# Transformer layer on eight cores: four gate/up groups moved ahead of the ranks, bf16 copies of sixteen shared weight units, earlier wqk loads

## The diff under test

Gate/up groups 0 to 3 of slice 0 are issued one per turn of the output loop's last four turns, ahead of `ranks`; ScalarE's silus and VectorE's products follow the same order. Shared units 8 to 23 are first copied to DRAM as bf16 during attention (five copies per head pair instead of three), and loaded from there by SyncE's queue instead of GpSimd's. A `wqk` load is issued one head pair earlier and waits for the pair whose buffer it takes. The places of slice 0's products in `act` change (`act_at`).

```diff
-CAST_AT = [(fc, p) for fc in range(FC) for p in (5, 14, 26)]
+NSHB = NUN - NSHA
+CAST_AT = [(fc, p) for fc in range(FC) for p in (5, 14, 17, 26, 29)]
+NEARLY = 4
+def act_at(kind, k, ic):
+    if kind == "e":
+        return ic * CAP
+    return (ic + IC // 2) % IC * 512 if k == 0 else IC * CAP + ic * 256
...
 def cast(e, r):
-            e.dma_start(wbf_h.ap()[r], wrt_h.ap()[E8 - 1, r]).then_inc(d_cast, 16)
+            if r < NSHB:
+                e.dma_start(wsb_h.ap()[r], wsh_h.ap()[NSHA + r]).then_inc(d_cs, 16)
+            else:
+                e.dma_start(wbf_h.ap()[r - NSHB], wrt_h.ap()[E8 - 1, r - NSHB]
+                            ).then_inc(d_cast, 16)
 def load_sh(e, u):
-            e.dma_start(shw[u][:], wsh_h.ap()[u]).then_inc(ld_sh[u], 16)
+            e.dma_start(shw[u][:], wsh_h.ap()[u] if u < NSHA
+                        else wsb_h.ap()[u - NSHA]).then_inc(ld_sh[u], 16)
...
 # sync, behind the stores of the residual sums
+                e.wait_ge(d_cs, 16 * NSHB)
+                e.wait_ge(p_wo, NB)
+                for u in range(NSHA, 20):
+                    load_sh(e, u)
                 for i in range(4):
                     e.wait_ge(st_xw[i], 16 * (NB // 4))
+                e.wait_ge(a_nx, 2 * NB)
+                for u in range(20, NUN):
+                    load_sh(e, u)
...
 # tensor
 def gate_up(kind, k, ic):
                     if q >= 2:
                         e.wait_ge(v_act, q - 1)
+                    else:
+                        e.wait_ge(v_x2, NB - 1 + q)
...
                 for t in range(NB + 4):
                     if t < NB:
                         project_o(t)
                     if 3 <= t < NB + 3:
                         turn_h2(t - 3)
                     if t >= 4:
                         logits(t - 4)
+                    if t >= NB:
+                        gate_up("s", 0, t - NB)
                 ranks()
-                for ic in range(IC):
+                for ic in range(NEARLY, IC):
                     gate_up("s", 0, ic)
...
 # scalar
                 for t in range(NB + 3):
                     if t >= 3:
                         keep_h2T(t - 3)
+                    if t >= NB:
+                        silus("s", 0, [t - NB])
...
-                silus("s", 0)
+                silus("s", 0, range(NEARLY - 1, IC))
...
 # vector
+                products("s", 0, range(NEARLY - 1))
                 e.wait_ge(p_lg, NB)
...
+                products("s", 0, [NEARLY - 1])
                 e.wait_ge(p_rk, 1)
...
-                products("s", 0)
+                products("s", 0, range(NEARLY, IC))
...
 # gpsimd, at the start of each head pair
-                        if 1 <= fc and fc + 1 < FC:
-                            e.wait_ge(p_u, 8 * fc)
-                            load_qk(fc + 1)
+                        if fc + 2 < FC:
+                            e.wait_ge(p_u, 8 * (fc + 1))
+                            load_qk(fc + 2)
...
-                e.wait_ge(p_wo, NB)
-                for u in range(NSHA, IC):
-                    load_sh(e, u)
...
-                for u in range(IC, 20):
-                    load_sh(e, u)
-
-                for i in range(4):
-                    e.wait_ge(st_xw[i], 16 * (NB // 4))
-                e.wait_ge(a_nx, 2 * NB)
-                for u in range(20, NUN):
-                    load_sh(e, u)
```

More of the change, by code:

```diff
@@ L47 @@
 CAST0 = (E8 - 1) * NUN
-CAST_AT = [(fc, p) for fc in range(FC) for p in (5, 14, 26)]
-assert len(CAST_AT) == NUN
+NSHB = NUN - NSHA
+CAST_AT = [(fc, p) for fc in range(FC) for p in (5, 14, 17, 26, 29)]
+assert len(CAST_AT) == NSHB + NUN
 def diag_of(i):
@@ L116, in build_nc @@
     wbf_h = nc.dram_tensor("wbf", [NUN, 128, UNIT], BF16, kind="Internal")
+    wsb_h = nc.dram_tensor("wsb", [NSHB, 128, UNIT], BF16, kind="Internal")
     h2_h = nc.dram_tensor("h2", [S, D], BF16, kind="Internal")
@@ L254, in build_nc @@
         ld_x = [sem(f"ld_x{i}") for i in range(NXT)]
-        d_cast = sem("d_cast")
+        d_cast, d_cs = sem("d_cast"), sem("d_cs")
         ld_wv = sem("ld_wv")
@@ L318, in cast @@
         def cast(e, r):
-            e.dma_start(wbf_h.ap()[r], wrt_h.ap()[E8 - 1, r]
-                        ).then_inc(d_cast, 16)
+            if r < NSHB:
+                e.dma_start(wsb_h.ap()[r], wsh_h.ap()[NSHA + r]
+                            ).then_inc(d_cs, 16)
+            else:
+                e.dma_start(wbf_h.ap()[r - NSHB], wrt_h.ap()[E8 - 1, r - NSHB]
+                            ).then_inc(d_cast, 16)
         def load_sh(e, u):
-            e.dma_start(shw[u][:], wsh_h.ap()[u]).then_inc(ld_sh[u], 16)
+            e.dma_start(shw[u][:], wsh_h.ap()[u] if u < NSHA
+                        else wsb_h.ap()[u - NSHA]).then_inc(ld_sh[u], 16)
         def turned(sc):
@@ L659, in logits @@
                     mm.then_inc(p_lg, 1)
[L661 to L667, removed]
                 def gate_up(kind, k, ic):
@@ L735, in down @@
                                 e.wait_ge(ld_sh[IC + ic // 2], 16)
-                            n = 512 if k == 0 else 256
-                            o = (0 if k == 0 else IC * CAP) + ic * n + b * 128
                         else:
@@ L743, in down @@
                                           16 * (m // NRING + 1))
-                            o = ic * CAP + b * 128
+                        o = act_at(kind, k, ic) + b * 128
                         for hf in range(2):
@@ L770, in ranks @@
                     mm.then_inc(p_rk, 1)
+                for t in range(NB + 4):
+                    if t < NB:
+                        project_o(t)
+                    if 3 <= t < NB + 3:
+                        turn_h2(t - 3)
+                    if t >= 4:
+                        logits(t - 4)
+                    if t >= NB:
+                        gate_up("s", 0, t - NB)
                 ranks()
-                for ic in range(IC):
+                for ic in range(NEARLY, IC):
                     gate_up("s", 0, ic)
@@ L919, in keep_h2T, with silus @@
                            ).then_inc(a_T, 1)
+                def silus(kind, k, ics=range(IC)):
+                    n = CAP if kind == "e" else (512 if k == 0 else 256)
+                    for ic in ics:
+                        q = GU0[kind, k] + ic
+                        e.wait_ge(p_g, q + 1)
+                        if q >= 2:
+                            e.wait_ge(v_act, q - 1)
+                        e.activation(sil[q % 2][:, 0:n], S2[q % 2][:, 0:n],
+                                     AF.Silu).then_inc(a_sl, 1)
                 e.wait_ge(p_pv, NST)
@@ L931, in _ @@
                              ).then_inc(a_th, 1)
[L933 to L941, removed]
                 def keep_rows(ex):
@@ L1157, in over_e, with products @@
                     return ap.unsqueeze(2).broadcast_to([128, NB, E8])
+                def products(kind, k, ics=range(IC)):
+                    n = CAP if kind == "e" else (512 if k == 0 else 256)
+                    for ic in ics:
+                        q = GU0[kind, k] + ic
+                        e.wait_ge(a_sl, q + 1)
+                        e.wait_ge(p_up, q + 1)
+                        if q == IC // 2:
+                            e.wait_ge(g_h, 2 * NB)
+                        o = act_at(kind, k, ic)
+                        e.tensor_mul(act[:, o:o + n], sil[q % 2][:, 0:n],
+                                     S2[q % 2][:, 512:512 + n]
+                                     ).then_inc(v_act, 1)
+                products("s", 0, range(NEARLY - 1))
                 e.wait_ge(p_lg, NB)
@@ L1226, in scale_rows @@
                                             ).then_inc(v_xs, 1)
[L1228 to L1238, removed]
                 def add_y(kind, k, b):
```

## What the kernel has to compute

```python
h = layernorm(x) * (1 + ca) + sa
x = x + ga * attention(h)                 # 16 heads of 64, causal, S = 2048, D = 1024
h = layernorm(x) * (1 + cb) + sb
logits = h @ gate_w                       # 8 experts, top 1
score  = sigmoid(max(logits)); e = argmax(logits)
shared = (silu(h @ sh_gate) * (h @ sh_up)) @ sh_down          # I = 2048
routed = (silu(xs @ rt_gate[e]) * (xs @ rt_up[e])) @ rt_down[e]   # xs = h * score
x = x + gb * (shared + routed)
```

## The kernel as it stood

| | before |
|---|---|
| time, median of 3 runs | 1492.58 us (1490.86 to 1503.54) |
| profiled execution: time / span of the slowest core | 1495.36 / 1493.8 us |
| busy PE / PEld / DVE / ACT / POOL | 1377.8 / 718.2 / 571.4 / 539.9 / 388.0 us |
| chain that ended last | PE 73%, DMA 10%, DVE 5%, ACT 5%, issue 4% |
| Q/K projection (L508), idle before it | 3.5 us, on DMA wqk<-wqk |
| loads of shared units (shw<-wsh) | 24, median 13.4 us from issue to landing |
| loads of bf16 copies (ring<-wbf) | 24, median 6.6 us |
| copies made during attention (wbf<-wrt) | 24, median 5.8 us |

### Its profile

The page is one execution under the profiler, slowest core; times in us unless marked ns, Lnnn a source line. Parts: engine busy times, 40 slices in busy tenths (PEclk is TensorE's granted clock), DMA queues, the critical chain, the costliest instruction groups (busy, mean ns, idle before and its releaser), DMA issues.

```text
span 1493.8 us, 23836 instructions; the slowest of 8 cores (1471.6 to 1493.8 us)
## 1 busy us (share of the span) xinstructions
PE 1377.8 (92%) x8080; PEld 718.2 (48%) x8080; DVE 571.4 (38%) x974; ACT 539.9 (36%) x799; POOL 388.0 (26%) x540
## 2 busy tenths in 40 slices
PE   4499999999998887699989999999999999999996
PEld 3244323333332244344647557567566576486463
DVE  6453566656433388113222132232232232332322
ACT  0575878778777756110111202202111111111010
POOL 2452222222221256621231230221121221212221
PEclk9999999999999999799989999999999999999999
DMA  9830565564343397998968968967977788679682
GB/s 288 205 103 15 140 142 119 150 156 113 72 71 85 67 285 262 153 161 168 174 133 186 172 148 171 179 161 154 194 177 151 168 188 144 166 168 166 154 283 101
DMA packets 67427, 235.09 MB, mean 157 GB/s; under 512 B 12000, under 2 KB 12016, under 8 KB 66928
## 3 DMA queue, kind: packets, MB, share of 16 engines
q0 software_dynamic: 43088, 155.25, 54.6%
q1 hardware_dynamic: 19616, 65.73, 13.6%
q10 hardware_dynamic: 4608, 12.58, 2.5%
HBM read 327.88 MB, written 46.19 MB: 250 GB/s over the span
## 4 chain that ended last, share of the span: by engine, by line
PE 73%; DMA 10%; DVE 5%; ACT 5%; issue 4%; another core or an unknown queue 1%; POOL 1%; DVEq 0%; ACTq 0%; POOLq 0%; SPq 0%
PE S L700 35%; PE z L747 9%; PE ut L747 8%; PE ut L508 6%; PE S L567 5%; PE z L591 4%; PE z L596 3%; ACT PT L894 2%; DMA xw<-x 2%; DMA xt<-x 2%; DMA wqk<-wqk 1%; DMA y<-XR,il_s 1%; DMA wm<-wmod 1%; PE S L526 1%; ACT xn L832 1%
## 5 line engine op out<-in xcount | busy, mean ns | idle before, releaser
L700 PE MATMUL S<-XgT,ring 128*128 128x384 bf16 x2048 | 334.3, 326 | 6.5 <-DVE act L1235 2.9
L940 ACT ACTIVATE sil<-S 128x384 f32<-128x384 f32 (+2 forms) x240 | 109.2, 456 | 633.8 <-PE S L700 583.4
L1235 DVE TENSOR_TENSOR act<-sil,S 128x384 bf16<-128x384 f32 (+2 forms) x240 | 122.2, 510 | 422.8 <-PE S L700 390.8
L700 PEld LDWEIGHTS S<-XgT,ring 128*128 128x128 bf16 x2048 | 200.2, 98 | 138.9 <-issue 7.5
L700 PE MATMUL S<-Hb,shw 128*128 128x256 bf16 (+1 forms) x1792 | 231.1, 291 | 7.7 <-DVE act L1235 4.8
L894 ACT ACTIVATE PT<-S 128x1024 bf16<-128x1024 f32 x224 | 212.9, 1029 | 47.5 <-PE S L567 46.9
L700 PEld LDWEIGHTS S<-Hb,shw 128*128 128x128 bf16 x1792 | 175.7, 98 | 62.9 <-issue 18.1
L315 POOL DMA_DIRECT2D ring<-wrt x168 | 89.8, 538 | 393.5 <-PE S L700 337.7
L1349 POOL TENSOR_SCALAR_AFFINE_SELECT PT<-PT 128x256 bf16<-128x256 bf16 x128 | 67.8, 538 | 269.8 <-ACT PT L894 218.4
L567 PE MATMUL S<-Qb,Kb 64*128 64x512 bf16 (+3 forms) x640 | 115.0, 353 | 14.5 <-ACT PT L894 11.9
L508 PE MATMUL ut<-Hb,wqk 128*128 128x512 bf16 x512 | 122.5, 384 | 3.5 <-DMA wqk<-wqk 3.5
(11 more groups left out here) (111 smaller groups left out, 1274.0 us busy)
## 6 DMA issues: line engine op xcount, KB each, us to landing
ring<-wrt POOLq DMA_DIRECT2D x168, 512.0 KB, 6.9
wm<-wmod SPq DMA_DIRECT2D x32, 512.0 KB, 6.2
wbf<-wrt POOLq DMA_DIRECT2D x24, 512.0 KB, 5.8
shw<-wsh POOLq DMA_DIRECT2D x24, 512.0 KB, 13.4
ring<-wbf POOLq DMA_DIRECT2D x24, 512.0 KB, 6.6
wf<-wmod SPq DMA_DIRECT2D x16, 512.0 KB, 10.5
xt<-x ACTq DMA_DIRECT2D x16, 512.0 KB, 10.1
xw<-x SPq DMA_DIRECT2D x16, 512.0 KB, 5.6
```

The costliest lines, as they stand in the source:

```text
L700: mm = e.matmul(out, w[:, m * 1024 + dc * 128: m * 1024 + (dc + 1) * 128], rhs, start=(dc == 0), stop=(dc == DC - 1), skip_group_check=True)
L940: e.activation(sil[q % 2][:, 0:n], S2[q % 2][:, 0:n], AF.Silu).then_inc(a_sl, 1)
L1235: e.tensor_mul(act[:, a0 + ic * n:a0 + (ic + 1) * n], sil[q % 2][:, 0:n], S2[q % 2][:, 512:512 + n]).then_inc(v_act, 1)
```

## On the chip

Change in run time: +1.1%.

The changed kernel takes 1512.13 us (median of 4 runs, 1509.25 to 1534.17) against 1492.67 us before (median of 4, 1490.86 to 1503.54): 1.0109 times as long, 95% interval 1.0073 to 1.0144. It is slower by about 1%. The profiled execution took 1509.25 us, with a slowest span of 1507.7 us (core 7) against 1493.8 us.

A forecast was written before the change was run, and what follows sets the result against it. The prediction took TensorE's serial chain at the seam to be on the path, the experts behind keeping TensorE 100% busy. Gains of 11.5 + 4.5 + 0.5, about 16 us, gave 1477 us, range 1467 to 1488 us.

The forecast's parts named there:

- The mechanism at the seam: Between output projection and slice 0 of the shared layer: four gate/up groups fill TensorE's holes of 1.41 to 3.22 us.
- The step that failed: In attention: sixteen more casting copies fall where the DMA share is 0.3 to 0.65 and cost nothing.
- The masks behind the wqk loads: In attention: GpSimd waits at each pair's start for TensorE's last unit, masks after that; 0.6 us for five pairs, 3 us.
- The saving: In attention: wqk loads issued a pair ahead save 3.5 us of waits.
- The early groups: Before the ranks: group 0 starts at about 591.7 us, four groups end by 609 to 610 us; gain 11 to 12 us.
- The standstill of ScalarE: At the shared layer: ScalarE stands still 15.1 us; sixteen units loaded as bf16 win back half of 9 us, 4 to 5 us.
- The slower side: Stall on the router's chain or last transposes, and masks over 1 us a pair: about 1500 us; chance 0.07.

## Looking back

### Why the prediction was wrong

The forecast was 1477 us, faster; the kernel takes 1512 us, 1.1% more than before. The mechanism at the seam was right, though not all of its gain came; the sum failed in attention, where the added copies were priced at nothing.

**The main cause: the sixteen added copies delay loads of attention that are consumed just in time.** The step that failed said that sixteen more casting copies "fall where the DMA share is 0.3 to 0.65 and cost nothing". They cost about 21 us on the slowest core: TensorE's wait for the accumulators of the value products rose from 2.4 to 23.5 us, because VectorE, which empties them, waited 25.5 us (before 3.9) for tiles of the modulation matrix, 512 KB each. Added alone to the kernel before, the copies made it 1.0144 times as long, with 24.3 us of that wait on the slowest core (3.1 to 24.3 over the cores); moved to the last three head pairs, where no such tile is loaded, they left 0.6 to 4.2 us of it; moved ahead of attention, they made one wait of 33.1 us and 1533.63 us. The mean DMA share of a stage hid this. What mattered was how long the slowest 512 KB loads of SyncE take that are issued beside copies (a median of 8.5 us before and of 18.7 us changed in the worst 30 us, while the median of all 32 stayed at 6 us) and that VectorE has three buffers for them.

The Trainium skill, page "DMA: Bandwidth & Descriptors", section "Issuing engines are not separate DMA queues", says that DMAs started by different engines run on the same 16 DMA engines and interleave; its section "Queues, rings and completion order" says that an engine takes turns between queues by the packet. The traces agree with the interleaving: with all sixteen copies issued ahead of attention, SyncE's queue was not stopped, but 228 of its packets shared 55 us with 596 of GpSimd's queue, and those took 93.7% of the engines' time, an estimated 1.4 us a packet (0.937 x 55 x 16 / 596). Turns by the packet would give little time to a queue whose packets are short beside such ones; that the turns were equal is not shown by these counts.

**The masks behind the wqk loads: right in kind, mis-sized.** The early weight loads of the Q/K projection make GpSimd wait, at the start of a head pair, for TensorE's last projection unit (eight matmuls) before it lays the next masks. The prediction priced five such waits at 0.6 us, 3 us. They are 1.64 us each: TensorE's waits for masks went from 2.4 to 10.6 us on every core. One of them, TensorE and GpSimd of the changed kernel, core 7:

```profile
187.05 1.89 PE L533 MATMUL ut<-Hb,wqk 128*128 128x512 bf16 x8
188.87 0.23 PE L592 MATMUL S<-Qb,Kb 64*128 64x128 bf16 x2
190.74 0.38 PE L616 MATMUL z<-PT,Vb 128*128 128x512 bf16 x1 [1.64 <-POOL PT L1379]
...
189.49 0.56 POOL L1318 DMA_DIRECT2D wqk<-wqk  x1 [3.91 <-PE ut L533]
190.06 1.48 POOL L1379 TENSOR_SCALAR_AFFINE_SELECT PT<-PT 128x256 bf16<-128x256 bf16 x4
```

The issue of the load alone takes 0.56 us. The price left out that GpSimd comes to it only when the unit has ended, at 188.94 us, and that one mask (0.41 us) follows it, while TensorE has but one short score step left to do. With the wqk loads put back in the changed kernel the 8.2 us went. The saving was as forecast on core 7 (3.5 us to 0.0), but 1.3 us in the mean of the cores; the two together are a loss. With the copies moved to the last three head pairs, the kernel took 1.006 of the time before with the early wqk loads and 0.9987 with the old ones, intervals apart.

**The early groups: the mechanism right, the gain not all theirs.** The prediction gave 11 to 12 us to four groups put into TensorE's holes before the ranks. The stretch from the output projection to the first transpose of gathered rows shrank by 9.6 us on core 7 and 8.9 us in the mean, though the one standstill in it grew from 7.4 to 10.4 us of TensorE's time on core 7. What the forecast did not see: with the early groups alone, on the old f32 loads, this stretch shrank by 6.8 us in the mean, and the time stays at 0.9988 of before (0.9963 to 1.0013), as 6.0 us come back in the experts. Waits, part of them for late residual tiles, are 2.6 us of these; the other 3.4 us are longer busy time of TensorE.

**The standstill of ScalarE: wrong.** Behind the ranks ScalarE stood still for 15.1 us. The prediction took this for a result of the casting loads and counted 4 to 5 us of gain when they left GpSimd's queue. They left, and the standstill stayed: on cores 4 to 7 ScalarE and VectorE stood still up to 18.9 us, and TensorE lost 6.4 to 14.9 us, where it had lost 3.1 to 7.4 us before. On cores 0 to 3 there was none, in this kernel as in the one before. In both kernels it begins 6 to 13 us after the first of GpSimd's 16 scatters of the slots, which take 20 us, and ends by 8 us behind the last; what it is stays open. The gain of 4 to 5 us was not there.

**The slower side** was named as possible at 1500 us, through a stall of ScalarE on the router's chain and costly masks. The masks did their part (8.2 us); the router's chain did not, as the ranks came without a wait, and the larger loss was not on the list. The chance of 0.07 was too low for a change that adds 16 times 512 KB of DMA beside a stage that TensorE fills to 95%.

The account for core 7: 21.1 us (accumulators) + 8.2 (masks) - 3.5 (wqk) make 25.8 of the 26.5 us that attention lost; 14.2 us were won behind it.

### What to carry to other kernels

A bulk transfer that nobody waits for still has a price, which is set by the loads issued beside it: before adding one, list which loads of that stretch are consumed just in time, how many buffers they have, and what they take to land, instead of reading the stage's mean DMA share. None of the three places tried here (spread, ahead, late) was free. One buffer more for these loads, or issuing them ahead of the bulk, might help; neither was tried. And an issuer that also does work on the path, as GpSimd with its masks, must not be made to wait for the path's last step only to start a load early.

### What the runs showed of the hardware that was not expected

Copies from DRAM to DRAM that cast f32 to bf16 are slow: with all sixteen issued ahead of attention, the window from 120 to 140 us shows 110 GB/s (counted in the bf16 that they write) at a DMA share of 1.00, where the end of the output projection of the changed kernel, with its plain loads and stores, reached 304 GB/s at 0.91 (590 to 610 us). A copy of 512 KB thus takes about 4.8 us of all engines (524,288 / 110,000), an estimate from that window.

The cores of each neighbouring pair differ. TensorE's wait for the accumulators of the value products in the changed kernel was 7.5 and 24.9 us on cores 0 and 1, 5.0 and 18.7 on 2 and 3, 7.0 and 21.1 on 4 and 5, 5.1 and 23.5 on 6 and 7; with the copies alone the longer wait was again on one core of each pair, not always the same one. The Trainium skill, page "HBM Reference", section "Specifications (TRN2)", says that the two cores of a pair share one domain's bandwidth. That one core of a pair fares better would fit this, if the neighbours are such pairs, but no run here changed one core alone, so it is not shown.
